# One-hot rows in eight wide operations a batch, and gathers that follow each other's landing

**Profiler page.** The page is one execution under the profiler, slowest core; times in us unless marked ns, Lnnn a source line. Parts: engine busy times, 40 slices in busy tenths (PEclk is TensorE's granted clock), DMA queues, the critical chain, the costliest instruction groups (busy, mean ns, idle before and its releaser), DMA issues.

```text
span 1573.8 us, 27057 instructions
## 1 busy us (share of the span) xinstructions
PE 1448.3 (92%) x9057; PEld 998.2 (63%) x9057; DVE 1219.0 (77%) x2467; ACT 929.3 (59%) x1687; POOL 777.0 (49%) x1717
## 2 busy tenths in 40 slices
PE   6899999867999998896999999899999999989998
PEld 5653334766899997885643334788875333468885
DVE  7789996855788777757889997677877999776643
ACT  4448886522666664565468888344644888754432
POOL 0565640288376534124666566667765666660000
PEclk9999999956999999998999999999998999999999
DMA  8765530011954564536645532211066454100001
GB/s 211 208 181 124 137 85 2 32 45 25 288 151 139 142 175 117 146 92 180 200 132 134 134 75 7 46 6 19 4 180 178 118 143 107 6 3 1 1 0 61
DMA packets 107606, 158.87 MB, mean 101 GB/s; under 512 B 33860, under 2 KB 75830, under 8 KB 107336
## 3 DMA queue, kind: packets, MB, share of 16 engines
q1 hardware_dynamic: 101964, 142.32, 30.4%
q0 software_dynamic: 5504, 14.83, 8.3%
HBM read 113.43 MB, written 39.06 MB: 97 GB/s over the span
## 4 chain that ended last, share of the span: by engine, by line
PE 53%; DVE 13%; POOL 5%; ACT 3%; issue 2%; DMA 2%; SPq 1%; DVEq 0%; ACTq 0%; POOLq 0%
PE psum L1644 17%; PE psum L1834 7%; PE psum L2118 7%; PE psum L1797 6%; PE psum L1823 6%; PE psum L2257 5%; POOL list_columns L1162 3%; POOL list_rows L1160 1%; PE psum L1707 1%; DVE bn L2467 1%; DMA raw_a<-in_L_cond_b 1%; DVE hid_lo L3144 1%; DVE x_norm L2495 1%; POOL moe_y_end L1189 1%; PE psum L2397 1%
## 5 line engine op out<-in xcount | busy, mean ns | idle before, releaser
L1563 ACT ACTIVATE probs<-psum 128x512 f32<-128x512 f32 x768 | 401.8, 601 | 83.9 <-PE psum L1823 83.4
L2655 DVE TENSOR_REDUCE minus_max<-psum 128x1 fp32r<-128x512 f32 x450 | 288.7, 683 | 35.3 <-PE psum L1797 33.9
L1797 PE MATMUL psum<-k_stack,q_stack 54*128 54x512 f32 x768 | 245.6, 454 | 9.6 <-DVE minus_max L2655 2.7
L1644 PE MATMUL psum<-x_split,w_hi 128*128 128x512 f32 (+1 forms) x684 | 243.3, 399 | 10.8 <-DVE x_tail L2513 4.2
L1823 PE MATMUL psum<-q_stack,k_stack 55*128 55x512 f32 x768 | 242.5, 448 | 0.8 <-ACT probs L1563 0.6
L1077 POOL TENSOR_TENSOR qr_m<-qr_m 64x8 f32<-64x8 f32 (+35 forms) x544 | 196.3, 361 | 42.6
L1834 PE MATMUL psum<-probs,o_t 128*19 128x512 f32 x1536 | 203.3, 601 | 6.1 <-ACT o_t L1542 3.2
L2650 DVE TENSOR_REDUCE minus_max<-psum 128x2 fp32r<-128x1024 f32 x159 | 194.0, 1220 | 17.6 <-PE psum L1797 17.5
L1823 PEld LDWEIGHTS psum<-q_stack,k_stack 55*128 55x128 f32 x768 | 118.2, 186 | 126.5 <-ACT probs L1563 115.4
L1797 PEld LDWEIGHTS psum<-k_stack,q_stack 54*128 54x128 f32 x768 | 115.6, 187 | 130.1 <-DVE minus_max L2655 62.4
L1072 POOL TENSOR_TENSOR qr_m<-qr_rows 64x288 f32<-64x288 f32 (+31 forms) x64 | 47.1, 736 | 242.6 <-DMA qr_rows<-qr_rows 242.6
(11 more groups left out here) (432 smaller groups left out, 3329.4 us busy)
## 6 DMA issues: line engine op xcount, KB each, us to landing
qk_parts_d<-qk_parts SPq DMA_DIRECT2D x48, 512.0 KB, 4.6
raw_b<-in_L_cond_w SPq DMA_DIRECT2D x36, 432.0 KB, 4.6
q_stack<-qk_parts_d SPq DMA_DIRECT2D x96, 144.0 KB
k_stack<-qk_parts_d SPq DMA_DIRECT2D x96, 144.0 KB
raw_a<-in_L_cond_w SPq DMA_DIRECT2D x36, 384.0 KB
q_stack<-qk_parts_d SPq DMA_DIRECT2D x96, 72.0 KB
k_stack<-qk_parts_d SPq DMA_DIRECT2D x96, 72.0 KB
moe_out_d<-branch SPq DMA_DIRECT2D x9, 576.0 KB, 3.5
```

The lines of the kernel that those rows point to most:

```text
L1563: act.activation(PE_[:, v // 4, 2 * hf + pr, :], psum[:, score_bank(16 * i + v), :], ACT.Exp, scale=SCALE).then_inc(s_e, 1)
L1644: i = pe.matmul(dst, a, r, start=(n == 0), stop=(n == len(terms) - 1))
L1797: return pe.matmul(psum[:, bank, :], Q6[half(hf, STK), g, pr, P * qt:P * qt + P], K6[half(hf, STK), g, pr, :], start=True, stop=True)
L2655: dve.tensor_reduce(MX[:, i % 2, col:col + 1], psum[:, bank, :], AX.X, ALU.max, negate=True).then_inc(s_mx, 1)
```

**Timings so far.**

| | before |
|---|---|
| median of 3 runs | 1578.13 us |
| profiled execution, its time / its span | 1575.58 / 1573.8 us |
| TensorE busy | 1448.3 us (92%) |
| VectorE / ScalarE / GpSimd busy | 1219.0 / 929.3 / 777.0 us |
| 320 to 342 us: TensorE busy, granted clock | 9.11 of 22.00 us, 0.51 |
| 342 to 360 us: TensorE busy, granted clock | 18.00 of 18.00 us, 0.50 |
| 360 to 384 us: TensorE busy, granted clock | 12.76 of 24.00 us, 0.71 |
| 405 to 430 us: TensorE busy, DMA share, rate | 21.81 of 25.00 us, 1.00, 284 GB/s |
| 720 to 745 us: TensorE busy, DMA share, rate | 12.58 of 25.00 us, 0.79, 235 GB/s |

**Task.**

```python
xf = xn.reshape(-1, C)                                   # 2048 tokens, 288 channels
gate_logits = xf @ w_gate                                # 4 experts
topk_logits, topk_idx = jax.lax.top_k(gate_logits, 2)
gates = jax.nn.softmax(topk_logits, axis=-1)
cw = jnp.sum(jax.nn.one_hot(topk_idx, 4) * gates[..., None], axis=1)
hmid = jax.nn.gelu(jnp.einsum('tc,ech->eth', xf, w1) + b1[:, None, :], approximate=True)
eo = jnp.einsum('eth,ehc->etc', hmid, w2) + b2[:, None, :]
moe = jnp.einsum('te,etc->tc', cw, eo).reshape(B, N, C)
x = x + g_mlp[:, None, :] * moe
```

**Change tried.**

- A batch's list one-hots are made in 8 GpSimd operations: two subtractions over all 8 pairs at once write distances in f32, and six comparisons with zero turn them into one-hot rows and columns; before there were 24 operations of 64 or 128 columns.
- GpSimd makes the slot one-hots of batches 0 to 2, VectorE those of the last batch alone. GpSimd makes the list one-hots of batch 0 ahead of the gathers of the first tile's rows, and those of batches 1 to 3 behind them.
- TensorE takes the first list product behind the tokens of the last batch, the others beside units 0, 1 and 3; 32 copies of `keep_clock` stand where 40 stood.
- VectorE splits first weights, computes the tile table and takes the lists at other places; three parts of the second tile's weights are asked for ahead of the lists.
- Each of the last gathers of four from (1, 2) on waits for the landing of the four before it.

```diff
+        GAP = at("list_distances", [P, TT * 2, P + LISTS], F32, ra + 22528)
...
             if l == 0:
                 events += [("q", l, i) for i in range(3 * (KC + 1))] + [("p", l)]
-            events += [(kind, first_set(l), i) for kind in ("1", "2") for i in range(3)]
+            if l == 0:
+                events += [(kind, -1, i) for i in range(3) for kind in ("1", "2")]
+            else:
+                events += [(kind, first_set(l), i) for kind in ("1", "2") for i in range(3)]
...
                 sp.wait_ge(s_tb, 1)
                 e = tile_expert(1)
+                load_tile_b2(1, e)
+                load_tile_w1(1, 0, e)
+                load_tile_w2(1, 0, e)
+                load_tile_w1(1, 1, e)
                 sp.wait_ge(s_tl, 1)
                 load_tokens(1)
                 load_tokens(2)
-                load_tile_b2(1, e)
-                for i in range(3):
-                    load_tile_w1(1, i, e)
-                    load_tile_w2(1, i, e)
+                load_tile_w2(1, 1, e)
+                load_tile_w1(1, 2, e)
+                load_tile_w2(1, 2, e)
...
-                gp.wait_ge(s_sp, b + 1)
+                gp.wait_ge(s_sp, b + 1 + (TT if b == B - 1 else 0))
                 if b == 0:
                     gp.iota(PLACE[:, :], pattern=[[1, P]], base=0, channel_multiplier=0, allow_small_or_imprecise_dtypes=True).then_inc(s_cn, 1)
-                    gp.iota(TKN[:, :, 0], pattern=[[P, NT]], base=0, channel_multiplier=0, allow_small_or_imprecise_dtypes=True).then_inc(s_cn, 1)
-                    gp.iota(TKN[:, :, 1], pattern=[[0, NT]], base=0, channel_multiplier=1, allow_small_or_imprecise_dtypes=True).then_inc(s_cn, 1)
-                    gp.wait_ge(s_cn, 9)
+                    gp.iota(TKN[:, :], pattern=[[0, 1]], base=0, channel_multiplier=1, allow_small_or_imprecise_dtypes=True).then_inc(s_cn, 1)
+                    gp.wait_ge(s_cn, 8)
+                where = [SPLITF[:, b, i, :, :].rearrange("p t k -> p (t k)").unsqueeze(2) for i in range(2)]
+                first, count = 8 * b, TT * 2
+                gp.tensor_tensor(GAP[:, :, 0:P], PLACE[:, :].unsqueeze(1).to_broadcast([P, count, P]),
+                                 where[0].to_broadcast([P, count, P]), ALU.subtract).then_inc(s_oh, 1)
+                gp.tensor_tensor(GAP[:, :, P:P + LISTS], PLACE[:, 0:LISTS].unsqueeze(1).to_broadcast([P, count, LISTS]),
+                                 where[1].to_broadcast([P, count, LISTS]), ALU.subtract).then_inc(s_oh, 1)
+                gp.wait_ge(s_oh, first + 2)
+                gp.tensor_scalar(rows.rearrange("p t k c -> p (t k) c"), GAP[:, :, 0:P], 0.0, None, ALU.is_equal).then_inc(s_oh, 1)
+                gp.tensor_scalar(cols[:, :, :, 1, :].rearrange("p t k c -> p (t k) c"), GAP[:, :, P:P + LISTS], 0.0, TKN[:, 0:1],
+                                 ALU.is_equal, ALU.mult).then_inc(s_oh, 1)
                 for t in range(TT):
-                    for k in range(2):
-                        row, col = SPLITF[:, b, 0, t, k:k + 1], SPLITF[:, b, 1, t, k:k + 1]
-                        gp.tensor_scalar(rows[:, t, k, :], PLACE[:, :], row, None, ALU.is_equal).then_inc(s_oh, 1)
-                        for i in range(2):
-                            gp.tensor_scalar(cols[:, t, k, i, :], PLACE[:, 0:LISTS], col, TKN[:, TT * b + t, i:i + 1],
-                                             ALU.is_equal, ALU.mult).then_inc(s_oh, 1)
+                    gp.tensor_scalar(cols[:, t, :, 0, :], GAP[:, 2 * t:2 * t + 2, P:P + LISTS], 0.0, float(P * (TT * b + t)),
+                                     ALU.is_equal, ALU.mult).then_inc(s_oh, 1)
+                gp.wait_ge(s_oh, first + 8)
+
+            def slot_hits(b):
+
+                gp.wait_ge(s_ix, b + 1)
+                gp.wait_ge(s_tr, 3 * (tn(0, 1, 2 + b % 2) + 1))
+                if b == 0:
+                    gp.wait_ge(s_cn, 6)
+                if b >= 2:
+                    gp.wait_ge(s_tk, b - 1)
+                for t in range(TT):
+                    gp.tensor_scalar(HOT[b % 2][:, t, :], IOTA[:, :], POS[:, TT * b + t, 0:1], None, ALU.is_equal).then_inc(s_ht, 1)
...
+                if (k, b) == (1, 2):
+                    gp.wait_ge(s_gk[0][2], 16 * TT)
+                elif (k, b) == (0, 3):
+                    gp.wait_ge(s_gk[1][2], 16 * TT)
+                elif (k, b) == (1, 3):
+                    gp.wait_ge(s_gk[0][3], 16 * TT)
                 for t in range(TT):
                     gp.indirect_dma_start(out=YG[k, b][:, t, :], out_offset=None, in_=YD[0:first_row(READY[b]), :],
                                           in_offset=bass.IndirectOffsetOnAxis(ap=IDY[:, TT * b + t, k:k + 1], axis=0)).then_inc(s_gk[k][b], 16)
...
             scale_of_rows(2)
+            slot_hits(0)
             scale_of_rows(3)
             list_hits(0)
-            list_hits(1)
+            slot_hits(1)
+            slot_hits(2)
             gather_rows(0)
-            list_hits(2)
-            list_hits(3)
+            for b in (1, 2, 3):
+                list_hits(b)
             gather_rows(1)
...
-                pe.wait_ge(s_oh, 24 * (b + 1))
+                pe.wait_ge(s_oh, 8 * (b + 1))
...
+                if b < B - 1:
+                    pe.wait_ge(s_ht, TT * (b + 1))
+                else:
+                    pe.wait_ge(s_sp, B - 1 + TT)
...
-                keep_clock(0, 4)
                 ranks(2)
                 turn_logits(3)
                 tokens(0)
                 tokens(1)
-                list_products(0)
-                keep_clock(0, 4)
+                keep_clock(0, 6)
+                tokens(2)
                 ranks(3)
                 keep_clock(0, 4)
-                tokens(2)
-                list_products(1)
-                keep_clock(0, 4)
                 tokens(3)
-                keep_clock(0, 40)
+                list_products(0)
+                keep_clock(0, 32)
                 turn_first()
...
-                    if j in (1, 2):
-                        list_products(j + 1)
+                    if j in (0, 1, 3):
+                        list_products(1 + (0, 1, 3).index(j))
...
+            def last_slot_hits():
+
+                b = B - 1
                 dve.wait_ge(s_cn, 6)
-                dve.wait_ge(s_tr, 3 * (tn(0, 1, 2 + b % 2) + 1))
-                if b >= 2:
-                    dve.wait_ge(s_tk, b - 1)
+                dve.wait_ge(s_tk, b - 1)
                 for t in range(TT):
                     i = TT * b + t
-                    dve.tensor_scalar(HOT[b % 2][:, t, :], IOTA[:, :], POS[:, i, 0:1], None, ALU.is_equal).then_inc(s_ht, 1)
+                    dve.tensor_scalar(HOT[b % 2][:, t, :], IOTA[:, :], POS[:, i, 0:1], None, ALU.is_equal).then_inc(s_sp, 1)
...
                 gate_ranks(1)
                 logit_rows(2)
-                slot_hits(0)
+                gate_ranks(2)
                 slots(1)
-                gate_ranks(2)
-                slot_hits(1)
-                logit_rows(3)
                 slot_split(1)
                 slots(2)
+                logit_rows(3)
                 gate_ranks(3)
-                slot_hits(2)
+                slot_split(2)
                 slots(3)
-                slot_hits(3)
-                slot_split(2)
+                last_slot_hits()
                 first_tokens()
                 slot_split(3)
-                tile_table()
                 split_lo_first(0, "1", 0)
+                split_lo_first(0, "2", 0)
+                tile_places()
                 for q in range(TT):
                     first_tails(q)
                 for h in range(2):
                     for c in range(KC + 1):
                         first_low(h, c)
-                for i in (1, 2):
-                    split_lo_first(0, "1", i)
-                for i in range(3):
-                    split_lo_first(0, "2", i)
+                tile_table()
+                split_lo_first(0, "1", 1)
                 for j in range(MOE_UNITS):
                     t, m = divmod(j, HM)
                     tile_parts(j)
@@ -3089,11 +3121,17 @@
                         tile_tails(t + 1)
                     if t + 1 < TILES and 0 <= m - turn_at(t) <= KC:
                         tile_low(t + 1, m - turn_at(t))
+                    if j == 0:
+                        split_lo_first(0, "2", 1)
                     if j == 1:
+                        split_lo_first(0, "1", 2)
+                    if j == 2:
+                        split_lo_first(0, "2", 2)
+                    if j == 3:
+                        token_lists()
+                    if j == 5:
                         gate_weights()
-                    if j == 2:
-                        token_lists()
-                    if j == 3:
+                    if j == 7:
```

(38 more changed lines are left out.)

**Outcome.** The edit cost 0.75% of the run time.

The change made the kernel slower: 1593.02 us (median of 12 runs) against 1579.41 us (12 runs of before, timed beside it), a ratio of 1.0075 with a 95% interval of 1.0048 to 1.0102. The profiled execution took 1594.48 us.

What follows compares the result with a forecast made beforehand. GpSimd's one-hots were taken to set the pace during routing, with TensorE, busiest overall, waiting there. Some 15 us gained at the head less 6 us at the last gathers gave 9 to 11 us under 1578.13: 1567 us, range 1552 to 1580.

Steps and rivals of the forecast that it cites:

- The gathers' price: At the last gathers, three more landings of 2 to 4 us between the groups lose 6 us on the next layer's chain.
- The gain at the head, 15 us: From routing to the second tile: token path, fewer copies, sooner lists and earlier weights together gain some 15 us.
- wide list one-hots: On GpSimd during routing: 9 to 12 us a batch instead of 16.
- a slot one-hot: On GpSimd, on the way to the first tile's tokens: 1.5 to 2.5 us for one of 512 columns.
- the 2 to 3 us on the token path: Ahead of the first tile: list products taken off the way, slot one-hots put on it, 2 to 3 us gained.
- the 3.5 us of copies: On TensorE: eight copies fewer of forty in 17.31 us give another 3.5 us.
- the last list product: On TensorE, at 383.46 us before, holding back the first tile: comes some 5 us sooner through wide list one-hots.
- weights asked for ahead of the lists: Remove most of TensorE's missing 3 us from 405 to 430 us and part of the slow clock before: about 5 us.
- The strongest way to be slower: Landings take the full 6.74 us, wide comparisons stay dear: 20 us lost at gathers, 1586 us; over 1% slower, chance 0.09.

**Why the prediction was wrong.**

The forecast was 1567 us, 9 to 11 us faster, within 1552 to 1580 us; measured were 1593.02 against 1579.41 us. The main cause is the waits of the last gathers: put into the kernel before by themselves they made it slower by a ratio of 1.0117, and taken out of the changed kernel they brought it from 1.0075 back to 0.9986 of before.

- **The gathers' price was half of what it is.** The prediction saw that each group of four now waits for the landing of the group before, that this lies on the chain to the next layer, and counted "three more landings of 2 to 4 us", which is 6 to 12 us, and took the lower end, 6 us. The mechanism was right and the size was off: from the first issue to the last landing of the sixteen gathers 13.0 us more passed, 40.9 for 27.8 us. The three landings took 3.83, 7.99 and 5.67 us, counted from the start of a group's last issue. With the restart of the issues they put 14.9 us more between the groups than stood there before, issues within the groups took 2.1 us longer, and the final landing got 4.0 us shorter, 2.74 for 6.74 us. That landing of 6.74 us fell in a stretch in which the 16 DMA engines were busy to a share of 0.79, and the estimate for the new ones should have started from it.
- **The gain at the head, 15 us, hardly came: this is the larger miss.** With the landing waits taken out, all the rest of the change gained 0.14% (0.9986, an interval that includes 1), and in the changed kernel the first of the sixteen gathers was issued only 1.6 us sooner. The single terms held up to the first tile: a batch's wide list one-hots took 10.8 us (9 to 12 were forecast), a slot one-hot 1.56 us (1.5 to 2.5), 32 copies 13.65 us where 40 took 17.31 us. The first tile's first product came 5.8 us sooner, at 360.30 for 366.14 us, where the 2 to 3 us on the token path and the 3.5 us of copies had been forecast. What failed is the addition of these gains to those of the lists and the weights, as if all lay on one path. The first tile's own units wait for the last list product, which was forecast some 5 us sooner and came 2.0 us sooner, at 381.49 for 383.46 us, and the 5.8 us shrank there. It came no sooner because the slot one-hots put on GpSimd hold the token products (TensorE waited 5.58 and 2.90 us for them), these hold the gathers of the first tile's rows, and the lists of three batches instead of two now stand behind those gathers, 33.8 for 32.6 us.
- **The weights were not what held back the second tile's start.** The prediction read 5 us out of weights asked for ahead of the lists. The first were asked for at 366.23 us, before at 387.91 us, and TensorE waited all the same: lists, addresses, gather of token rows, transposes and splits take 25 to 26 us from the last list product to the second tile's first product in the kernel before, in the changed one, and in those without the landing waits. The second tile started 1.0 us sooner (407.65 for 408.64 us). One later wait of 1.75 us, ahead of 427.60 us, did lie behind a weight load before and is gone; but the wait at the second tile's start grew from 1.45 to 3.59 us, and VectorE, which splits its rows, works without a pause from 394.92 to 407.54 us there, 5.0 us of it on gate weights and row places, which the change had moved; whether those cost time was not tried. With the landing waits out of both kernels, moving the slot one-hots back to VectorE brought the last list product and the second tile forward by 7.7 us alike, and the kernel by 4.6 us.
- **The strongest way to be slower came nearest, half by luck.** It named full landings and little won at the head, for 1586 us, with a chance of 0.09. Of its two conditions the landings came near, 3.83 to 7.99 us. The other, wide comparisons as dear a column as narrow ones, didn't: 128 columns took 699 ns before, 1024 took 2867 ns, half as much a column. Little was won for the reason above.

Not settled: the profiled executions are 18.9 us apart, the medians 13.6 us. The 11.4 us by which the last landing came later leave 7.5 us of later layers in that pair. From the last landing to the end the kernel before took 823.4 us and the changed one 830.9 us, but without the waits it took 828.2 us and with two groups under way 831.2 us, and the profiled execution of before was itself 3.8 us faster than its median. So such differences between single executions can't be put down to the waits. The waits alone cost 17.7 us by the medians (a ratio of 1.0085 to 1.0150) and 12.2 us up to the last landing. A slower clock behind them is part of the rest: 0.89 from 760 to 800 us, 0.99 in the kernel before, an estimated 4 us at most in that stretch (40 us times 0.10). What else is in it stays open.

**What to carry to other kernels.**

A wait for the landing of the group just issued puts the whole landing between two groups; a wait that reaches back one group more also bounds what is under way, and cost nothing here (26.9 us against 40.9 us for the same sixteen gathers). When work is moved onto another engine, a sum of what came in and what went out is not enough: here 20.9 us saved and 18.5 us brought in left 2 us by the sum, but taking the 18.5 us away again gained 7.7 us only, and GpSimd's wait ahead of the row gathers grew from 8.10 to 13.65 us. Follow the path through the moved operations to what others wait for, with the waits in it, and add up only gains that lie on one path: 5.8 us at the first tile were 1.0 us at the second. And before a load is moved forward, find in the trace what the consumer's first operation waited for last; it may be another chain.

**What the runs showed of the hardware.**

Four like gathers (147 KB each) landed 2.74 to 7.99 us after the start of the last issue. The longest landing fell in the stretch from 728 to 742 us, with a DMA share of 0.82, the shortest from 754 to 762 us, with 0.44, where nothing but the gathers and one small transfer of GpSimd's queue was moved. That the other transfers make the difference was not tried by itself. The Trainium skill, page "DMA: Bandwidth & Descriptors", section "Anatomy of one DMA — SWDGE (gpsimd) path", gives about 2.0 us of fixed cost for a DMA issued by GpSimd, most of it the receipt of the last write, and bytes at 436 GB/s behind it, by which 147 KB would be an estimated 2.3 us. The least loaded landing, 2.74 us, comes near that; the others took 1.4 to 2.9 times as long as it.

A wide subtraction on GpSimd holds up VectorE. Timeline of the kernel after, operations of GpSimd and VectorE's beside them:

```profile
311.93 1.90 POOL L1165 TENSOR_TENSOR list_distances<-list_places,slot_places 128x1024 f32<-128x1024 f32 x1
...
312.48 1.42 DVE L2871 TENSOR_TENSOR compare_pairs<-logits 128x64 f32<-128x64 f32 x1
313.83 1.08 DVE L2872 TENSOR_TENSOR compare_pairs<-logits 128x64 f32<-128x64 f32 x1
314.91 2.80 POOL L1170 TENSOR_SCALAR list_rows<-list_distances 128x1024 bf16<-128x1024 f32 x1
...
316.06 0.22 DVE L2874 TENSOR_TENSOR compare_pairs<-compare_pairs 128x64 f32<-128x64 f32 x1
```

VectorE's comparisons of 64 columns, each with two inputs, took 1.42 and 1.08 us here and 0.23 and 0.22 us for the batch before, when GpSimd had no such operation; the first ends at 313.90 us, 0.07 us after the subtraction, and the second at 314.91 us, 0.09 us after the next one (313.78 to 314.82 us). The Trainium skill, page "SBUF — State Buffer", section "SBUF: two separate sides", says that a VectorE operation with two inputs and a GpSimd operation that reads this memory share a pair of ports, which one of them holds for its whole length. The trace agrees for the two subtractions, not for the comparison with one input behind them (314.91 to 317.71 us): VectorE's third operation took 1.09 us beside its start, and the fourth, in the last row, 0.22 us in its midst.

On GpSimd the comparison, with one input, was dearer than the subtraction, with two: 2.87 us against 1.90 us for 1024 columns. The comparison writes bf16 and the subtraction f32; which of the two differences costs was not tried.
